# Softmax exponentials per head, with accumulated sums, in a fused cross attention, Mamba-2 and cross attention kernel on eight cores

## The chip, the cores and the metric

The kernel runs on the 8 cores of one Trainium2 chip, without communication between them. The time is the device time in microseconds of the slowest core; smaller is better. Each core has five engines with a queue of instructions each: TensorE (PE; PEld is its weight load), VectorE (DVE), ScalarE (ACT), GpSimd (POOL) and SyncE (SP, which issues most of the DMAs). They meet through semaphores only, and each runs its queue in order.

## What is computed

Input x is 4 x 1024 tokens of 256 features, ctx 4 x 77 tokens of 256. Two layers follow each other; the first one is what the change touches:

```python
# layer 0: cross attention, 16 heads of 64, 77 keys, then layer norm
scores = einsum('bqhd,bkhd->bhqk', q, k) / sqrt(64)
scores = where(mask, -inf, scores)
out = einsum('bhqk,bkhd->bqhd', softmax(scores), v) @ Wo + bo
h = layer_norm(x + out)
# layer 1: Mamba-2 block (causal convolution, softplus step, decays,
# scan over tokens, gate with silu(z), RMS norm), then cross attention, 8 heads
```

## The kernel before

A core has one batch row and one half of its 1024 tokens. It works on tiles of 128 tokens, eight per core: four tiles of the first half, of which only the scan's state is wanted (the state is kept or cleared by `bounds`), and four whole tiles whose output is stored. After a prologue that loads the weights and joins them (queries with keys, values with output weights), every engine runs a list `steps` of blocks with a lag each: in pass i a block with lag n works on tile i - n. `run_steps` writes this out, so the order of a list is the order of that engine's queue. Passes 0 to 8 use `steps`, passes 9 to 12 `last_steps`, where no tile enters any more. In one pass i:

- scores of tile i (PE `scores0`, L1113): three groups of 6, 6 and 4 heads into PSUM banks 0, 1 and 2 (6 x 77 = 462 columns, 4 x 77 = 308), with the mask added by a third matmul;
- softmax of tile i: VectorE takes the largest of each head and subtracts it (`s0_shift_first`, `s0_shift_rest`, L753 and L759) into the buffer sc0, which frees the bank; ScalarE takes three exponentials in place (`s0_exps_first`, `s0_exps_rest`, L557); VectorE sums (`s0_sums`, L865), sets the sums of wholly masked heads (L867), takes the reciprocal (L869) and normalises (`s0_norm`, L874);
- attention output of tile i-1: PE turns the probabilities (`turn_probs0`, and the third part inside `attend0`), ScalarE copies them (`p0_move`, `p0_move_last`, L563 and L566), PE multiplies with the values (L1139); then the layer norm: `y0_add` (L787), `y0_square` on ScalarE (L600), `y0_scale` on VectorE (L797) and GpSimd (L435, L437: reciprocal root), `y0_norm` (L802);
- tile i-2: RMS norm and projections of the Mamba block: `h_square` (ACT L642), `h_scale` (POOL), `hn_norm` (DVE L838), `turn_hn` (PE L1147), `hn_move` (ACT L658), `project_bc`, `project_dt`, `project_in` (PE L1160, L1191; for a whole tile also z, L1181), `conv_in_bc`, `conv_in_x` (ACT L664, L667), `dt_exps` (ACT L680), the softplus as a series of small operations `dt_first` and then between the convolution steps (DVE L899 to L922), the convolution of x on VectorE (`conv_x_first`, `conv_x_rest`, twelve L934) and of B and C on GpSimd (`conv_bc`, L513 and L516); `gate_tanh` (ACT L684) and `gate_in` (DVE L964) for z;
- tile i-3: `turn_x` (PE L1229), `decays` (PE L1242, L1243: running sums of the decay exponents; L1241: C against B), `decay` (ACT L633: their exponentials), `x_weight` (POOL L473), `x_weigh` (ACT L617, eight of 64 columns), or for whole tiles `x_move`, `decays_between`, `seg_exps`, `causal`, `mix`, `x_dt`, `x_tail`;
- tile i-4: `add_state`, `next_state`, and for whole tiles the output of the scan, the gate, `turn_u`, `u_square`, `u_scale`, `project_out`, `x2_add`; tile i-5: the second attention.

The order around the change is written by hand: on ScalarE `gate_tanh` stands ahead of `p0_move_last`, on VectorE `gate_in` stands between the first four convolution steps and the other eight, and `y0_add` behind them. On GpSimd `u_scale` stands ahead of `conv_bc`. dt and the running sums use corners of PSUM bank 2, x of every tile uses bank 6. A group of instructions of one line is listed under that line; L934 is the convolution step of any channel block.

Of the kernel before, what the change touches and what calls it, by code (L numbers as in the profile page):

```python
# [159 lines left out]
def build(nc, a, out):  # L160
    ctx = ExitStack()
    with ctx:
# [46 lines left out]
        mx0, sm0 = sb("mx0", [P, H0]), sb("sm0", [P, H0])  # L209
# [59 lines left out]
        s0_sub = [sem(f"s0_sub{g}") for g in range(3)]  # L269
        s0_exp, s0_sum, s0_fix, s0_rec, s0_prob = (sem(n) for n in ("s0_exp", "s0_sum", "s0_fix", "s0_rec", "s0_prob"))  # L270
# [120 lines left out]
        def _(pool):  # L391
# [354 lines left out]
        def _(dve):  # L746
            def shifted(groups, gs, sc, mx, ready, mxs, sub, turned, value, read):
# [697 lines left out]
```

## Time and profile before

| | before |
|---|---|
| median of 3 runs, us | 279.76 (279.2 to 281.88) |
| the profiled execution, us | 280.51 |
| its span on the slowest core (core 4), us | 278.7 |
| spans of the eight cores, us | 269.8 to 278.7 |
| mean granted TensorE clock of the cores | 0.907 to 0.955 |
| busy: TensorE, weight loads | 238.0 (85%), 183.2 (66%) |
| busy: VectorE, ScalarE, GpSimd | 200.4 (72%), 118.9 (43%), 106.3 (38%) |

The profile is of one execution on its slowest core, times in microseconds from the span's start. A busy TensorE is not one at its peak. In the timeline, "[1.13 <-POOL st L437]" means that the engine stood idle for 1.13 us before this instruction, and what ended that. Passes begin with `h_square` on ScalarE: pass 2 at 69.70, pass 3 at 86.42, pass 4 at 106.24, pass 5 at 123.77, pass 6 at 141.40, pass 7 at 161.09, pass 8 at 181.89, pass 9 at 206.24.

### The profile page before, as it was taken

How to read it: one execution, taken by the hardware profiler on the slowest of the kernel's cores; microseconds unless marked ns; L12 is line 12 of the kernel's file. 1: busy time of each engine (PE TensorE's matmuls, PEld its weight loads, DVE VectorE, ACT ScalarE, POOL GpSimd, SP SyncE). 2: the span in 40 equal slices, each digit the busy share in tenths (PEclk: the TensorE clock that was granted, in tenths of full speed). 3: DMA queues.
4: the chain of work that ended last, by engine and by line, in shares of the span. 5: the costliest groups of instructions: out<-in, count | busy, mean ns of one | idle time of the engine just before them, and what ended most of it. 6: DMA issues, size and time to landing. Idle time of an engine off the chain costs nothing. (4 is left out here: it accounts for less than half of the span.)

```text
span 278.7 us, 3789 instructions; the slowest of 8 cores (269.8 to 278.7 us)
## 1 busy us (share of the span) xinstructions
PE 238.0 (85%) x1153; PEld 183.2 (66%) x1153; DVE 200.4 (72%) x501; ACT 118.9 (43%) x332; POOL 106.3 (38%) x172
## 2 busy tenths in 40 slices
PE   5499959989895997998979969679958989599895
PEld 3498758667773875857757657368826767377683
DVE  5046891257897867989989899884985699865651
ACT  1006310142635545657558456417533644252521
POOL 9100400011343304534455367195668446533200
PEclk9658986999999599999999999968995999979999
DMA  5999500010101001000010000000000000000000
GB/s 100 286 276 300 174 1 0 2 39 1 39 2 39 1 0 40 2 14 25 4 39 1 18 3 0 19 0 4 0 0 0 4 1 0 19 0 22 0 21 19
DMA packets 10660, 10.56 MB, mean 38 GB/s; under 512 B 1808, under 2 KB 10000, under 8 KB 10640
## 3 DMA queue, kind: packets, MB, share of 16 engines
q1 hardware_dynamic: 10208, 9.87, 12.2%
q10 hardware_dynamic: 432, 0.45, 1.0%
q8 instruction: 10, 0.16, 0.2%
q14 instruction: 10, 0.08, 0.1%
HBM read 9.79 MB, written 0.52 MB: 37 GB/s over the span
## 5 line engine op out<-in xcount | busy, mean ns | idle before, releaser
L1139 PE MATMUL ps<-vo,pT 128*128 128x256 f32 (+1 forms) x200 | 47.9, 388 | 1.0 <-ACT pT L563 1.0
L1139 PEld LDWEIGHTS ps<-vo,pT 128*128 128x128 f32 (+1 forms) x200 | 37.6, 195 | 8.5 <-issue 4.0
L934 DVE SCALAR_TENSOR_TENSOR xbc<-raw,cols,xbc 128x128 f32<-128x128 f32 x96 | 37.9, 410 | 1.1 <-ACT xbc L667 1.1
L1122 PE MATMUL ps<-qk,xT 128*128 128x462 f32 (+1 forms) x96 | 37.1, 509 | 0.6 <-DVE qk L983 0.6
L1160 PEld LDWEIGHTS ps<-hnT,w_in 128*128 128x128 f32 x180 | 23.7, 208 | 6.5 <-ACT hnT L658 5.3
L1160 PE MATMUL ps<-hnT,w_in 128*128 128x128 f32 x180 | 25.6, 296 | 1.7 <-ACT hnT L658 1.4
L557 ACT ACTIVATE sc<-sc 128x462 f32<-128x462 f32 (+1 forms) x32 | 16.4, 527 | 24.8 <-DVE sc L759 24.3
L1122 PEld LDWEIGHTS ps<-qk,xT 128*128 128x128 f32 x96 | 18.0, 191 | 13.3 <-issue 11.0
L435 POOL TENSOR_SCALAR st<-st 128x1 f32<-128x1 f32 x24 | 5.8, 243 | 53.9 <-ACT junk L600 31.3
L513 POOL TENSOR_TENSOR bc_part<-raw,cols 128x128 f32<-128x128 f32 (+1 forms) x24 | 13.4, 557 | 20.3 <-ACT xbc L667 19.1
L759 DVE TENSOR_TENSOR sc<-ps,mx 128x462 f32<-128x462 f32 (+1 forms) x32 | 17.9, 559 | 2.3
L516 POOL TENSOR_TENSOR xbc<-xbc,bc_part 128x128 f32<-128x128 f32 (+1 forms) x24 | 18.6, 777 | 1.9
L753 DVE TENSOR_REDUCE mx<-ps 128x6 f32<-128x462 f32 (+1 forms) x32 | 17.6, 550 | 1.8 <-PE ps L1126 1.0
L667 ACT ACTIVATE xbc<-raw,cols 128x128 f32<-128x128 f32 x44 | 18.7, 484 | 0.5
L520 POOL TENSOR_TENSOR xb<-xb,rv 128x256 f32<-128x256 f32 x8 | 5.9, 734 | 32.9 <-DMA xb<-in_x 32.9
L563 ACT COPY pT<-ps 128x512 f32<-128x512 f32 (+1 forms) x28 | 12.8, 489 | 8.2 <-PE ps L1132 8.1
L1132 PE MATMUL ps<-ident,sc 128*128 128x128 f32 (+1 forms) x100 | 15.3, 286 | 0.8 <-DVE vo L983 0.5
L1132 PEld LDWEIGHTS ps<-ident,sc 128*128 128x128 f32 (+1 forms) x100 | 12.3, 146 | 5.3 <-issue 2.7
L437 POOL TENSOR_TENSOR st<-st,mhalf 128x1 f32<-128x1 f32 x24 | 13.2, 549 | 2.0
L874 DVE TENSOR_TENSOR sc<-sc,sm 128x1232 f32<-128x1232 f32 x8 | 13.4, 1670 | 0.1
L1109 PE MATMUL ps<-wo,vz 128*128 128x256 f32 (+1 forms) x34 | 10.6, 487 | 2.9 <-DVE vz L1043 2.9
L1266 PE MATMUL ps<-wqT,seg 128*128 128x64 f32 x64 | 11.0, 345 | 2.1 <-DVE seg L832 2.1
(173 smaller groups left out, 484.8 us busy)
## 6 DMA issues: line engine op xcount, KB each, us to landing
w_in<-in_in_proj SPq DMA_DIRECT2D x1, 1288.0 KB, 16.9
wk<-in_Wk SPq DMA_DIRECT2D x4, 256.0 KB, 10.0
wqT<-in_WqT SPq DMA_DIRECT2D x1, 1024.0 KB, 11.2
xT<-in_xT SPq DMA_DIRECT2D x8, 128.0 KB, 2.2
wv<-in_Wv SPq DMA_DIRECT2D x1, 1024.0 KB, 9.3
wo<-in_Wo SPq DMA_DIRECT2D x1, 1024.0 KB, 13.0
xb<-in_x SPq DMA_DIRECT2D x8, 128.0 KB, 2.2
w_out<-in_out_proj SPq DMA_DIRECT2D x1, 512.0 KB, 12.0
```

The lines of the kernel that those rows point to most:

```text
L513: pool.tensor_tensor(bc_part[:, 0:c - JB, :], raw[:, JB:c, k - 1:k - 1 + P], cw[:, JB:c, k - 1:k].to_broadcast([P, c - JB, P]), ALU.mult). ...
L516: pool.tensor_tensor(x, x, bc_part[:, 0:c - JB, :], ALU.add).then_inc(bc_tap[k], 1)
L557: return act.activation(sc[:, h0 * SK:h1 * SK], sc[:, h0 * SK:h1 * SK], ACT.Exp)
L667: e = act.activation(xbc[:, t % 3, j, :], raw[:, j, HALO:], ACT.Identity, bias=cb[:, j:j + 1], scale=cw[:, j, HALO:TAPS])
L753: dve.tensor_reduce(mx[:, h0:h1], ps[g][:, 0:(h1 - h0) * SK].rearrange("p (h k) -> p h k", k=SK), axis=AX_X, op=ALU.max).then_inc(mxs[g], 1)
L759: dve.tensor_tensor(sc[:, h0 * SK:h1 * SK].rearrange("p (h k) -> p h k", k=SK), ps[g][:, 0:(h1 - h0) * SK].rearrange("p (h k) -> p h k", k ...
L874: dve.tensor_tensor(s, s, sm0[:, :].unsqueeze(2).to_broadcast([P, H0, SK]), ALU.mult).then_inc(s0_prob, 1)
L934: i = dve.scalar_tensor_tensor(x, raw[:, j, k - 1:k - 1 + P], cw[:, j, k - 1:k], x, ALU.mult, ALU.add)
L1122: pe.matmul(ps[g][:, 0:w], xT[:, k, :], qk0[:, k, h0 * SK:h0 * SK + w], start=(k == 0), stop=False)
L1132: m = pe.transpose(dst[0:rows, i * P:(i + 1) * P], sc[:, k * P:k * P + rows], ident[:, :])
L1139: m = pe.matmul(acc, pT[0:rows, k, :], vo[0:rows, k * D:(k + 1) * D], start=(k == 0), stop=(k == len(kts) - 1))
L1160: m = pe.matmul(ps[6 + g][:, c:c + P], w_in[:, k, DI + j * P:DI + (j + 1) * P], hnT[:, k, :], start=(k == 0), stop=(k == KD - 1))
```

## The change

The first attention's subtractions go. VectorE takes the largest negated (`s0_most`), and ScalarE takes one exponential per head straight out of the PSUM bank, with that number as its bias and the sum accumulated beside it: 16 instructions per tile instead of three, in three blocks of 6, 6 and 4 heads. The separate sum goes. The banks are now freed by the exponentials. The rest are orders and banks: `decays` and `decay` come early in the pass, right behind `add_state` and `hn_move`; dt and the running sums move to bank 5 and x of tiles 0 to 5 to bank 1, with the waits that this needs; C against B becomes a block of its own (`cross`); `turn_x` comes ahead of `attend0` and `turn_u` behind `project_in`; on ScalarE `gate_tanh` stands behind `p0_move_last`, the third block of exponentials and `u_square`; on VectorE fixing the sums and normalising stand between `y0_scale` and `y0_norm`; on GpSimd `x_weight` stands ahead of `conv_bc`.

```diff
-        mx0, sm0 = sb("mx0", [P, H0]), sb("sm0", [P, H0])
+        mx0, sm0 = sb("mx0", [P, H0]), sb("sm0", [P, 2, H0])
-        x_ps, z_ps, inter_ps = ps[6], ps[7], ps[7]
+        x_ps = [ps[1] if t < TILES - 2 else ps[6] for t in range(TILES)]
+        z_ps, inter_ps = ps[7], ps[7]
-        dt_ps = ps[2][:, 256:256 + HM]
-        cs_ps = ps[2][:, 0:2 * HM]
+        dt_ps = ps[5][:, D:D + HM]
+        cs_ps = ps[5][:, D + HM:D + 3 * HM]
...
 # GpSimd
-                     (u_scale, 4), (conv_bc, 2), (x_weight, 3), (y0_scale, 1), (x_dt, 3), (x_tail, 3), (x2_scale, 4), (x_skip, 3)]
+                     (u_scale, 4), (x_weight, 3), (conv_bc, 2), (y0_scale, 1), (x_dt, 3), (x_tail, 3), (x2_scale, 4), (x_skip, 3)]
...
 # ScalarE
+            def s0_exps(g, t):
+                act.wait_ge(s0_max[g], t + 1)
+                act.wait_ge(p0_turned[2], max(t - 1, 0))
+                for hd in range(*G0[g]):
+                    at = (hd - G0[g][0]) * SK
+                    e = act.activation(sc0[:, t % 2, hd * SK:(hd + 1) * SK], ps[g][:, at:at + SK], ACT.Exp,
+                                       bias=mx0[:, hd:hd + 1], accum_out=sm0[:, t % 2, hd:hd + 1])
+                e.then_inc(s0_exp[g], 1)
...
-            steps = [(conv_silu, 3), (h_square, 2), (s0_exps_first, 0), (hn_move, 2), (s0_exps_rest, 0),
-                     (p0_move, 1), (conv_in_bc, 2), (dt_exps, 2), (u_move, 4), (conv_in_x, 2), (u_square, 4), (gate_tanh, 2),
-                     (p0_move_last, 1), (mask, -1), (x_move, 3), (decay, 3), (b_move, 3), (x_weigh, 3), (y0_square, 1), (x2_square, 4),
+            steps = [(conv_silu, 3), (h_square, 2), (s0_exps_first, 0), (hn_move, 2), (decay, 3), (p0_move, 1), (s0_exps_second, 0),
+                     (conv_in_bc, 2), (dt_exps, 2), (conv_in_x, 2), (u_move, 4), (p0_move_last, 1), (s0_exps_third, 0), (u_square, 4), (gate_tanh, 2),
+                     (mask, -1), (x_move, 3), (x_weigh, 3), (b_move, 3), (y0_square, 1), (x2_square, 4),
                      (seg_exps, 3)]
...
 # VectorE
+            def s0_most(gs, t):
+                for g in gs:
+                    h0, h1 = G0[g]
+                    dve.wait_ge(s0_ready[g], t + 1)
+                    dve.tensor_reduce(mx0[:, h0:h1], ps[g][:, 0:(h1 - h0) * SK].rearrange("p (h k) -> p h k", k=SK),
+                                      axis=AX_X, op=ALU.max, negate=True).then_inc(s0_max[g], 1)
...
             def causal(t):
-                dve.wait_ge(cs_exp, t + 1)
+                dve.wait_ge(g_done, full(t + 1))
...
             def s0_sums(t):
-                dve.reduce_sum(sm0[:, :], sc0[:, t % 2, :].rearrange("p (h k) -> p h k", k=SK), AX_X).then_inc(s0_sum, 1)
...
-            steps = [(from_state, 4), (conv_out, 3), (s0_shift_first, 0), (hn_norm, 2), (gate, 4), (s0_shift_rest, 0),
-                     (next_state, 4), (bound_state, 3), (dt_in, 2), (s0_sums, 0), (dt_first, 2), (s0_norm, 0), (conv_x_first, 2),
-                     (gate_in, 2), (conv_x_rest, 2), (y0_add, 1), (y0_scale, 1), (causal, 3), (x2_add, 4), (y0_norm, 1), (mix, 3),
+            steps = [(from_state, 4), (conv_out, 3), (s0_most_first, 0), (hn_norm, 2), (gate, 4), (s0_most_rest, 0),
+                     (next_state, 4), (bound_state, 3), (dt_in, 2), (dt_first, 2), (conv_x_first, 2),
+                     (gate_in, 2), (conv_x_rest, 2), (y0_add, 1), (y0_scale, 1), (causal, 3), (x2_add, 4), (s0_sums, 0), (s0_norm, 0), (y0_norm, 1), (mix, 3),
                      (xn_norm, 4)]
...
 # TensorE
             def project_dt(t):
-                pe.wait_ge(s0_sub[2], upto(t + 3))
-                if t > 1:
-                    pe.wait_ge(cs_exp, t - 1)
-                    pe.wait_ge(gm_ready, full(t - 1))
-                pe.wait_ge(y_sum, full(t - 1))
+                pe.wait_ge(cs_exp, t)
...
             def turn_x(t):
                 pe.wait_ge(xbc_ready, t + 1)
+                if t < TILES - 2:
+                    pe.wait_ge(s0_exp[1], upto(t + 4))
...
             def decays(t):
                 pe.wait_ge(a_ready, t + 1)
-                pe.wait_ge(dt_step, 2 * upto(t + 2))
+                pe.wait_ge(hnT_ready, upto(t + 2))
...
             steps = [(turn_xn, 5), (mix, 4), (scores0, 0), (turn_probs0, 1), (turn_hn, 2), (add_state, 4),
-                     (project_bc, 2), (project_dt, 2), (turn_u, 4), (project_in, 2), (attend0, 1), (turn_x, 3), (decays, 3), (turn_b, 3),
+                     (decays, 3), (project_bc, 2), (project_dt, 2), (project_in, 2), (turn_x, 3), (turn_u, 4), (attend0, 1), (cross, 3), (turn_b, 3),
                      (project_out, 4), (decays_between, 3), (inherit, 3)]
```

In `last_steps` of ScalarE and TensorE `decay` and `decays` move in the same way, behind `hn_move` and `add_state`; there `gate_tanh` keeps its place.

## Rows read from the trace of the kernel before

**Rows 1.** Windows by pass: us; busy of PE, PEld, DVE, ACT, POOL; PEclk, DMA share, GB/s.

```profile
69.70:86.42 16.72, 15.93 (x87) 12.08 (x84) 14.09 (x46) 8.26 (x23) 5.94 (x12) 1.00 0.06 17
86.42:106.24 19.82, 16.51 (x71) 13.16 (x72) 14.74 (x47) 10.63 (x33) 5.37 (x14) 0.83 0.05 14
106.24:123.77 17.53, 15.94 (x86) 11.86 (x85) 15.75 (x48) 10.63 (x33) 7.64 (x15) 1.00 0.06 17
...
141.40:161.09 19.69, 17.85 (x95) 13.17 (x94) 17.91 (x49) 11.82 (x36) 9.40 (x15) 1.00 0.07 22
```

**Rows 2.** Timeline of one pass: start, us, engine, line, operation, count [idle before].

```profile
105.72 0.48 DVE L802 SCALAR_TENSOR_TENSOR h<-hg,st,rv 128x256 f32<-128x256 f32 x1 [3.42 <-POOL st L437]
...
106.86 0.63 DVE L753 TENSOR_REDUCE mx<-ps 128x6 f32<-128x462 f32 x1
...
109.35 0.62 ACT L658 ACTIVATE hnT<-ps,cols 128x128 f32<-128x128 f32 x2 [0.46 <-PE ps L1147]
...
112.28 0.28 ACT L664 COPY raw<-ps 128x128 f32<-128x128 f32 x1
...
112.99 0.19 ACT L680 ACTIVATE dts<-dts 128x8 f32<-128x8 f32 x1
...
113.80 0.32 DVE L899 TENSOR_SCALAR dts<-dts 128x8 f32<-128x8 f32 x1
...
115.26 1.65 DVE L874 TENSOR_TENSOR sc<-sc,sm 128x1232 f32<-128x1232 f32 x1
...
116.83 0.54 DVE L934 SCALAR_TENSOR_TENSOR xbc<-raw,cols,xbc 128x128 f32<-128x128 f32 x1
...
118.66 0.37 PE L1243 MATMUL ps<-dt_a,after 128*128 128x8 f32 x2
...
119.63 1.75 ACT L617 ACTIVATE dbxt<-ps,ecs 128x64 f32<-128x64 f32 x8
...
120.99 0.42 DVE L787 SCALAR_TENSOR_TENSOR h<-ps,xb 128x256 f32<-128x256 f32 x1
...
123.25 0.48 DVE L802 SCALAR_TENSOR_TENSOR h<-hg,st,rv 128x256 f32<-128x256 f32 x1 [1.13 <-POOL st L437]
```

**Rows 3.** Groups by line and shape: busy us, mean ns | idle before.

```profile
L865 DVE TENSOR_REDUCE sm<-sc 128x16 f32<-128x1232 f32 x8 | 11.5, 1432 | 1.4 <-ACT sc L557 1.4
...
L759 DVE TENSOR_TENSOR sc<-ps,mx 128x462 f32<-128x462 f32 x16 | 10.2, 640 | 1.3
...
L557 ACT ACTIVATE sc<-sc 128x462 f32<-128x462 f32 x16 | 9.4, 590 | 17.1 <-DVE sc L759 16.6
...
L759 DVE TENSOR_TENSOR sc<-ps,mx 128x308 f32<-128x308 f32 x16 | 7.7, 479 | 0.9
...
L557 ACT ACTIVATE sc<-sc 128x308 f32<-128x308 f32 x16 | 7.2, 464 | 7.8 <-DVE sc L759 7.8
...
L658 ACT ACTIVATE hnT<-ps,cols 128x128 f32<-128x128 f32 x16 | 5.0, 363 | 12.1 <-PE ps L1147 12.1
...
L642 ACT ACTIVATION_READ_ACCUMULATOR junk<-h 128x1 f32 x8 | 1.5, 186 | 0.0
```

**Rows 4.** Timeline of TensorE ahead of the stretch at the low clock.

```profile
88.76 0.44 PE L1147 MATMUL ps<-ident,hn 128*128 128x128 f32 x2 [2.42 <-DVE hn L838]
```

**Rows 5.** Timelines of the passes from 141.40 and 181.89, and near the end.

```profile
145.28 1.06 PE L1160 MATMUL ps<-hnT,w_in 128*128 128x128 f32 x8
...
152.56 0.27 ACT L563 COPY pT<-ps 128x128 f32<-128x128 f32 x1 [0.92 <-PE ps L1132]
...
155.18 0.68 DVE L964 SCALAR_TENSOR_TENSOR wk<-wk,ps 128x512 f32<-128x512 f32 x1
...
197.33 0.69 DVE L964 SCALAR_TENSOR_TENSOR wk<-wk,ps 128x512 f32<-128x512 f32 x1 [0.66 <-ACT wk L684]
...
197.60 0.27 ACT L563 COPY pT<-ps 128x128 f32<-128x128 f32 x1 [0.30 <-PE ps L1132]
...
248.34 0.48 DVE L970 SCALAR_TENSOR_TENSOR x<-ps,st,h 128x256 f32<-128x256 f32 x1 [1.79 <-PE ps L1307]
```

More of the change, by code:

```diff
@@ L268, in build @@
         s0_max = [sem(f"s0_max{g}") for g in range(3)]
-        s0_sub = [sem(f"s0_sub{g}") for g in range(3)]
-        s0_exp, s0_sum, s0_fix, s0_rec, s0_prob = (sem(n) for n in ("s0_exp", "s0_sum", "s0_fix", "s0_rec", "s0_prob"))
+        s0_exp = [sem(f"s0_exp{g}") for g in range(3)]
+        s0_fix, s0_rec, s0_prob = (sem(n) for n in ("s0_fix", "s0_rec", "s0_prob"))
         p0_turned = [sem(f"p0_turned{g}") for g in range(3)]
@@ L735, in _ @@
             p0_move(0)
-            s0_exps_rest(1)
-            run_steps(SECOND, [s for s in steps[early:] if s[0] not in (s0_exps_rest, p0_move)], whole_only, carried_only)
+            s0_exps_second(1)
+            s0_exps_third(1)
+            run_steps(SECOND, [s for s in steps[early:] if s[0] not in (s0_exps_second, s0_exps_third, p0_move)], whole_only, carried_only)
             run_steps(REST, steps, whole_only, carried_only)
-            last_steps = [(h_square, 2), (xn_move, 5), (conv_silu, 3), (hn_move, 2), (u_square, 4), (conv_in_bc, 2), (dt_exps, 2), (conv_in_x, 2),
-                          (gate_tanh, 2), (u_move, 4), (s1_exps, 5), (x_move, 3), (decay, 3), (b_move, 3),
+            last_steps = [(h_square, 2), (xn_move, 5), (conv_silu, 3), (hn_move, 2), (decay, 3), (u_square, 4), (conv_in_bc, 2), (dt_exps, 2), (conv_in_x, 2),
+                          (gate_tanh, 2), (u_move, 4), (s1_exps, 5), (x_move, 3), (b_move, 3),
                           (x2_square, 4), (seg_exps, 3), (p1_move, 5)]
@@ L1053, in _ @@
             moves(range(VO_FILL, QK1_FILL))
-            s0_shift_first(1)
+            s0_most_first(1)
             moves(range(QK1_FILL, VO1_FILL))
             moves(range(VO1_FILL, FILLS))
-            s0_shift_rest(1)
-            run_steps(SECOND, [s for s in steps if s[0] not in (s0_shift_first, s0_shift_rest)], whole_only, {next_state})
+            s0_most_rest(1)
+            run_steps(SECOND, [s for s in steps if s[0] not in (s0_most_first, s0_most_rest)], whole_only, {next_state})
             run_steps(REST, steps, whole_only, {next_state})
@@ L1235, in decays, with cross @@
                 pe.wait_ge(a_ready, t + 1)
-                pe.wait_ge(dt_step, 2 * upto(t + 2))
+                pe.wait_ge(hnT_ready, upto(t + 2))
                 pe.wait_ge(cs_exp, t)
+                pe.wait_ge(uT_ready, JX * full(t - 1))
+                pe.wait_ge(o_ready, full(t - 2))
+                pe.matmul(cs_ps[:, 0:HM], tri[:, :], dt_a_t, start=True, stop=True)
+                pe.matmul(cs_ps[:, HM:], after[:, :], dt_a_t, start=True, stop=True).then_inc(cs_done, 1)
+            def cross(t):
+                pe.wait_ge(xbc_ready, t + 1)
+                pe.wait_ge(s0_exp[2], upto(t + 4))
                 pe.wait_ge(gm_ready, full(t))
                 pe.wait_ge(y_sum, full(t))
-                if t >= PRE:
-                    pe.matmul(g_ps, xbc[:, t % 3, JB, :], xbc[:, t % 3, JC, :], start=True, stop=True)
-                pe.matmul(cs_ps[:, 0:HM], tri[:, :], dt_a_t, start=True, stop=True)
-                pe.matmul(cs_ps[:, HM:], after[:, :], dt_a_t, start=True, stop=True).then_inc(cs_done, 1)
+                pe.matmul(g_ps, xbc[:, t % 3, JB, :], xbc[:, t % 3, JC, :], start=True, stop=True).then_inc(g_done, 1)
             def turn_b(t):
@@ L1383, in _ @@
             run_steps(REST, steps, whole_only, carried_only)
-            last_steps = [(turn_xn, 5), (mix, 4), (turn_hn, 2), (add_state, 4), (project_bc, 2), (project_dt, 2),
-                          (project_in, 2), (scores1, 5), (turn_u, 4), (turn_x, 3), (decays, 3), (turn_b, 3),
+            last_steps = [(turn_xn, 5), (mix, 4), (turn_hn, 2), (add_state, 4), (decays, 3), (project_bc, 2), (project_dt, 2),
+                          (project_in, 2), (scores1, 5), (turn_u, 4), (turn_x, 3), (cross, 3), (turn_b, 3),
                           (project_out, 4), (decays_between, 3), (turn_probs1, 5), (inherit, 3), (attend1, 5)]
```

62 lines of the change are left out of this document (35 added, 27 removed).

## The prediction

> **What bounds the kernel now.** The busy shares of the whole span (VectorE 72%, ScalarE 43%, TensorE 85%) are means over unlike stages and name no engine, so I cut the span at each h_square of ScalarE into passes [rows 1]. From 106.24 to 123.77 VectorE is busy 15.75 of 17.53 us and ScalarE 10.63. The pass before it takes 19.82 at a granted clock of 0.83, which is part of it at 1.2 GHz instead of 2.4; the pass from 141.40 takes 19.69. The timeline of one pass [rows 2] then shows who waits: from y0_norm at 105.72 to y0_norm at 123.25 VectorE stops once for long, 1.13 us behind GpSimd's y0_scale, and is back to back otherwise. So these passes go at VectorE's pace, and ScalarE has room. Passes 9 to 12 hold no scores of the first attention; the exponentials change nothing there.
>
> **What goes and what comes.** VectorE loses per tile the subtractions, 0.64 + 0.64 + 0.48 = 1.76, and the sum of 1.43 [rows 3]: 3.2 us in 17.5. ScalarE loses two exponentials of 0.59 and one of 0.46 and gets 16, each with a read of the accumulator behind it. The price of one such head decides nearly everything, and no row shows it. By the nearest rows [rows 3]: 128 columns out of PSUM with one per-partition operand took 363 ns (hn_move). A column costs (590 - 464)/154 = 0.82 ns, so 77 columns take 363 - 51 x 0.82 = 321 ns. Two hn_moves together take 0.62 [rows 2] although each lasts 0.36, so neighbours overlap by 0.1; the accumulator read lasts 186 ns and overlaps in the same way. A head thus holds ScalarE for 0.32 - 0.1 + 0.19 - 0.1 = about 0.32 us. From below: x_weigh's eight of 64 columns take 1.75 [rows 2], some 0.2 apart, 0.214 for 77, if the read cost nothing. From above: 0.32 + 0.19 = 0.51, if nothing overlaps. I take 0.32: six heads 1.92, four 1.28, sixteen 5.1 in place of some 1.4 of ScalarE's time.
>
> The Trainium skill ("ScalarE: Activation LUTs", What ACT_TABLE_LOAD costs) puts an ACTIVATE with a pointer bias at about 280 ns plus 0.833 ns a column, and the overlap of neighbours at 93 ns. By it a head would be 0.344 - 0.093 + 0.094 = 0.345, and the sum below 2.2 us higher, an estimate; it speaks against cutting one exponential in sixteen.
>
> **A plain pass (4 and 5), walked from y0_norm = 0.** The first maximum ends where it did, at 1.77 (106.86 + 0.63 against 105.72) [rows 2]. Six heads: 1.8 to 3.72. hn_move, queued behind them, 0.62: 4.34 (it ended at 4.25 before). Now ScalarE's next instruction is decay, a new wait: TensorE's four small matmuls of decays (0.37 for the second pair, about as much for the first, and a hand-off) come only behind hn_move, so cs_done is there at 5.1 and decay ends at 5.34. What waits meanwhile is p0_move, the second six heads, conv_in_bc and dt_exps. p0_move's two copies of 512 columns, about 0.5 each (0.59 for 462, neighbours overlapping): 6.3. Six heads: 8.2. conv_in_bc to dt_exps 0.71 (112.28 to 112.99): 8.9; dt_exps and hand-off 0.25: 9.17. Before, dt_exps came at 7.27. VectorE is through with maxima, hn_norm, next_state and dt_in by about 7, so it now stands idle two microseconds: its saved 3.2 us are not work on the path any more. From there dt_first takes 1.46 (113.80 to 115.26), the twelve convolution steps 4.16 (116.83 to 120.99): 14.8. I add 0.45, because these steps now lie beside GpSimd's conv_bc, where the first step of the old pass took 0.54 while the twelve run 0.35 apart: 15.25. Without that cost it would be 0, were all of them slowed it would be 1.5. y0_add to y0_norm holds 2.26 - 1.13 = 1.13 of work: 16.4. In the old gap of 1.13 now stand two small operations (0.45) and the normalisation, 1.45 alone (1.65 in the row beside GpSimd): 18.3. Old 17.53, so +0.75 in each of passes 4 and 5. The gap is filled, but the work put there is longer than the gap.
>
> **The other passes.** Pass 0 has nothing beside it: behind the first maximum stood three subtractions (1.76), two maxima (1.1), the last exponential (0.46) and the sum (1.43), 4.75, and now stand sixteen heads, 5.1: +0.35, and the value blocks and fills hang behind it. Pass 1: sums and norm (1.9) come into the same gap of 1.1 ahead of y0_norm: +0.8. Pass 2 has no decays (-1.0) and a first maximum 0.7 earlier: 16.6 against 16.72 [rows 1], about -0.2 with the hand-offs. Pass 3: the low clock of 86 to 106 came after TensorE had waited 2.42 us for hn_norm [rows 4]; in the new walk TensorE comes later to this point (its products end at 13.7, the next scores 1.2 after y0_norm), the wait falls under 1 us, and I let the clock stay up: 18.3 against 19.8, -1.5. If it falls as before, +0.5 instead.
>
> Pass 6 is the first with z. On ScalarE gate_tanh moves behind p0_move_last and s0_exps_third, and VectorE's gate_in with eight convolution steps waits for it. TensorE: decays end at 5.1; project_bc to p0_move_last took 7.28 (145.28 to 152.56) [rows 5], paced by TensorE, and turn_x, four matmuls now ahead of attend0, adds 0.6: p0_move_last at 13.0. Its two copies 0.3, four heads 1.28, gate_tanh 0.57: gate_in at 15.2, where it stood at 14.3 (155.18 less 140.88, the y0_norm 0.52 ahead of that pass's h_square at 141.40): +0.9. y0_add moves with it, and the sums and norm add 1.9 - 1.13 = 0.8: +1.7. Pass 7 goes the same way: +0.6 at gate_in and +1.2 for sums and norm ahead of y0_norm and the mixing: +1.8.
>
> Pass 8 has no heads, but the new order: decays (+0.85 with the wait for hn_move) and turn_x (+0.6) stand ahead of attend0, so p0_move_last goes from 197.60 to 199.05; then its copies 0.3 and u_square 0.6, and only now gate_tanh at 200.0, 0.6: gate_in at 200.6 for 197.33 [rows 5], +3.3. GpSimd has u_scale ahead of conv_bc and u_scale waits for the later u_square, so conv_bc slips as far and gives nothing back. Passes 9 to 12: decays moves out from ahead of project_out, whose end VectorE awaited for 1.79 at 248.34 [rows 5]: the matmuls of decays at 1.2 GHz, -0.9. The early decay on ScalarE lies there beside waits of other things, 0.
>
> x_weight ahead of conv_bc and the second sums buffer: 0, as decay comes 4 us earlier and nothing awaits them; the cover is gone only if cs_done were later than conv_in_bc, then conv_bc's start moves with it. The banks: x in bank 1 until pass 8 makes turn_x wait for the second heads (8.2, at the time when project_in ends at 8.3): 0 to +0.5, taken 0. Scores wait for the heads to leave the bank: those end 4 us ahead, 0.
>
> **Sum.** 0.35 + 0.8 - 0.2 - 1.5 + 1.5 + 1.7 + 1.8 + 3.3 - 0.9 = +6.85. The profiled execution took 280.51 around its span of 278.7; it lies 0.75 above the median of 279.76. So 287.4 for that one, 286.6 against the median. I give 287. Some 90 heads lie on the path (16, 6, four times 12, twice 10), so a head at 0.214 takes 9.5 off, one at 0.51 puts 17 on.
>
> **Rivals.** A, not slower: the accumulator reads pass beside the next head, as nothing in the rows forbids; a head costs 0.214 and the sum becomes -2.7: 277. It decides at the head's price: below 0.245 the whole is no slower. For it: x_weigh's spacing. Against: each accumulator read in the trace holds the next instruction for 0.09. B, heads in full series, 0.51: 304. For it: no row has two accumulating instructions in a row, so a read might drain the engine. Against: what follows a read starts before its end. C, gate_in's lateness costs nothing, since y0_add had to wait for attend0 and GpSimd anyway: 0.9, 0.6 and 3.3 go, 282. Against: the row at 120.99 and its like in passes 6 to 8 follow VectorE's own steps, not attend0. D, the clock: TensorE at 1.2 GHz in pass 3 as before (+2) and once more for a like stretch in a later pass (+2): 291. For it: pass 3 has such a stretch now; against: TensorE's new waits are shorter than the 2.42.
>
> **How the numbers follow.** Forecast 0.55, A 0.14, B 0.08, C 0.13, D 0.10. A measurement here tells about 1% from no change: below 277.0 is faster, above 282.6 slower. A splits into 0.07 faster and 0.07 same, C into 0.02, 0.07 and 0.04; of the forecast 0.01 and 0.04 fall so low. Faster 0.10, same 0.18, slower 0.72. The range 277 to 296 leaves out about half of A and most of B; the forecast's own, with the head between 0.28 and 0.38 and the convolution's 0 to 1.5, is 283 to 293.
>
> **What would show it.** In the changed profile: ScalarE's heads about 0.32 apart, six in 1.9; VectorE idle some 2 us ahead of the first operation behind dt_exps in every tile pass, released by ScalarE; y0_norm to y0_norm at about 18.3 in passes 4 and 5; gate_in released by gate_tanh at 15.2 in pass 6 and some 3 us late in pass 8; no idle ahead of y0_norm; the clock at 1.00 through pass 3. Heads 0.25 apart or less would overturn it, as would a gate_in that follows VectorE's own work.

## The result, and the profile after

Median of the kernel after 293.04 us (291.59 to 296.01, 4 runs), of the kernel before on the same chip 280.09 (279.2 to 281.88, 4 runs): ratio 1.0464, 95% interval 1.0419 to 1.0509. It is 4.6% slower. The direction and the range of the prediction hold; its 287.0 is 6 us short. The profiled execution took 292.91 around a span of 291.2 on core 1. ScalarE is busy 144.4 us (118.9 before), VectorE 178.1 (200.4): the work left VectorE as planned, and the time rose.

Each pass, from y0_norm to y0_norm, read off the timelines of all eight cores (out_add is the addition that ends a tile's output):

| pass | before | forecast | after |
|---|---|---|---|
| 2 | 16.7 | 16.6 | 16.7 |
| 3 | 19.0 to 19.8 | 18.3 | 18.3 to 19.4 |
| 4 | 17.5 | 18.3 | 18.3 |
| 5 | 17.6 | 18.4 | 18.4 on four cores, 19.6 to 20.2 on four |
| 6 | 19.7 to 21.0 | 21.4 | 24.4 on five cores, 21.5 on three |
| 7 | 20.1 to 20.7 | 21.9 | 22.4 on five cores, 25.1 to 25.2 on three |
| 8 | 24.1 to 24.7 | 27.6 | 28.5 to 29.9 |
| from there to the last out_add, core 0 | 71.1 | 70.2 | 69.0 |

The timeline of pass 4 after, to set beside [rows 2]: start, duration, engine, line, and in brackets the idle time ahead and who ended it.

```profile
105.40 0.48 DVE L823 SCALAR_TENSOR_TENSOR h<-hg,st,rv 128x256 f32<-128x256 f32 x1 [0.51 <-POOL st L438]
107.20 0.33 ACT L651 ACTIVATE sc<-ps,mx 128x77 f32<-128x77 f32 x1 [0.78 <-DVE mx L791]
107.37 1.12 DVE L859 TENSOR_SCALAR hn<-h,st 128x256 f32<-128x256 f32 x1 [0.20 <-POOL st L438]
...
107.52 0.32 ACT L651 ACTIVATE sc<-ps,mx 128x77 f32<-128x77 f32 x1
...
109.02 0.65 ACT L671 ACTIVATE hnT<-ps,cols 128x128 f32<-128x128 f32 x2
...
113.98 0.19 ACT L693 ACTIVATE dts<-dts 128x8 f32<-128x8 f32 x1
114.20 0.37 DVE L916 TENSOR_SCALAR dts<-dts 128x8 f32<-128x8 f32 x1 [2.56 <-ACT dts L693]
...
120.21 0.41 DVE L808 SCALAR_TENSOR_TENSOR h<-ps,xb 128x256 f32<-128x256 f32 x1
121.75 1.44 DVE L891 TENSOR_TENSOR sc<-sc,sm 128x1232 f32<-128x1232 f32 x1
121.82 1.78 POOL L438 TENSOR_TENSOR st<-st,mhalf 128x1 f32<-128x1 f32 x1
...
123.70 0.48 DVE L823 SCALAR_TENSOR_TENSOR h<-hg,st,rv 128x256 f32<-128x256 f32 x1 [0.51 <-POOL st L438]
```

Heads follow each other by 0.30 (107.20, then 107.52, six until 109.02). VectorE, back to back in [rows 2], now stands idle for 2.56 us until dt_exps (L693), 8.6 us into the pass. At the end the normalisation (L891) takes the gap ahead of y0_norm, and GpSimd's pow (L438, the reciprocal root of y0_scale) beside it takes 1.78; elsewhere it takes 0.55. VectorE is through with 1.44 and still waits 0.51 for GpSimd.

Passes 6 and 8 after, the same core, to set beside [rows 5]:

```profile
146.48 0.44 PE L1166 MATMUL ps<-ident,hn 128*128 128x128 f32 x2 [2.44 <-DVE hn L859]
151.26 3.46 PE L1179 MATMUL ps<-hnT,w_in 128*128 128x128 f32 x16
158.86 0.27 ACT L564 COPY pT<-ps 128x128 f32<-128x128 f32 x1 [1.83 <-PE ps L1150]
160.39 0.60 ACT L697 ACTIVATE wk<-ps 128x512 f32<-128x512 f32 x1
161.03 0.69 DVE L981 SCALAR_TENSOR_TENSOR wk<-wk,ps 128x512 f32<-128x512 f32 x1 [2.84 <-ACT wk L697]
...
207.32 1.97 PE L1157 MATMUL ps<-vo,pT 128*128 128x256 f32 x8 [1.43 <-ACT uT L706]
210.48 0.59 ACT L697 ACTIVATE wk<-ps 128x512 f32<-128x512 f32 x1
211.10 0.69 DVE L981 SCALAR_TENSOR_TENSOR wk<-wk,ps 128x512 f32<-128x512 f32 x1 [5.04 <-ACT wk L697]
211.46 0.61 POOL L514 TENSOR_TENSOR bc_part<-raw,cols 128x256 f32<-128x256 f32 x1
```

gate_tanh (L697) runs behind p0_move_last (L564) and the heads; VectorE waits 2.84 us for it in pass 6 and 5.04 in pass 8, where conv_bc (L514) starts late too. And in pass 6 TensorE, after waiting 2.44 us for hn_norm, needs 3.46 for project_in's sixteen matmuls, which take 2.03 in pass 4. That is the lower of its two clocks, as the windows of these passes show (us; busy of PE, PEld, DVE, ACT, POOL; granted clock; DMA share, GB/s):

```profile
86.04:105.40 19.36, 16.06 (x75) 13.14 (x74) 11.82 (x43) 13.77 (x62) 6.53 (x14) 0.82 0.06 15
105.40:123.70 18.30, 16.59 (x91) 12.32 (x90) 13.51 (x44) 13.56 (x62) 7.62 (x15) 1.00 0.06 16
123.70:143.33 19.63, 17.12 (x88) 12.95 (x87) 13.53 (x44) 13.78 (x62) 7.62 (x15) 0.91 0.06 15
143.33:167.65 24.32, 20.89 (x93) 15.85 (x92) 15.22 (x44) 14.88 (x64) 9.25 (x15) 0.86 0.06 17
```

The two belong together. On core 2, where pass 6 runs at a granted clock of 1.00 and takes 21.5, gate_in comes 14.9 into the pass and waits for gate_tanh for 0.60, not 2.84:

```profile
156.46 0.69 DVE L981 SCALAR_TENSOR_TENSOR wk<-wk,ps 128x512 f32<-128x512 f32 x1 [0.60 <-ACT wk L697]
```

So four suspects stand in the profile: the gate's place, the normalisation's place, the heads ahead of dt_exps, and the clock. The theory going in: the gate and the normalisation are two separate costs paid in full. The rivals are that the clock is the whole excess, or that the heads are.

### The profile page after: what moved, and what is told of

Read it like the earlier page. It is cut to its first block and busy times, and to the rows that moved or that the text cites. A ratio compares the mean times of both kernels' runs of the same rounds, so it can differ in the third digit from the quotient of the medians.

```text
span 291.2 us, 4005 instructions; the slowest of 8 cores (283.8 to 291.2 us)
## 1 busy us (share of the span) xinstructions
PE 245.6 (84%) x1153; PEld 188.9 (65%) x1153; DVE 178.1 (61%) x469; ACT 144.4 (50%) x564; POOL 108.2 (37%) x172
## 3 DMA queue, kind: packets, MB, share of 16 engines
q1 hardware_dynamic: 10208, 9.87, 11.4%
## 5 line engine op out<-in xcount | busy, mean ns | idle before, releaser
L651 ACT ACTIVATE sc<-ps,mx 128x77 f32<-128x77 f32 x128 | 39.8, 346 | 9.9 <-DVE mx L791 9.8
L951 DVE SCALAR_TENSOR_TENSOR xbc<-raw,cols,xbc 128x128 f32<-128x128 f32 x96 | 39.2, 424 | 3.3 <-ACT xbc L680 3.3
L1179 PE MATMUL ps<-hnT,w_in 128*128 128x128 f32 x180 | 31.6, 340 | 0.8 <-ACT hnT L671 0.8
L1179 PEld LDWEIGHTS ps<-hnT,w_in 128*128 128x128 f32 x180 | 29.0, 249 | 1.0 <-ACT hnT L671 1.0
L651 ACT ACTIVATION_READ_ACCUMULATOR sc<-ps,mx 128x1 f32 x128 | 29.0, 226 | 0.0
L514 POOL TENSOR_TENSOR bc_part<-raw,cols 128x128 f32<-128x128 f32 (+1 forms) x24 | 12.4, 515 | 24.7 <-ACT xbc L680 23.5
L438 POOL TENSOR_TENSOR st<-st,mhalf 128x1 f32<-128x1 f32 x24 | 20.6, 857 | 2.0
L564 ACT COPY pT<-ps 128x512 f32<-128x512 f32 (+1 forms) x28 | 13.1, 501 | 10.0 <-PE ps L1150 9.9
L517 POOL TENSOR_TENSOR xbc<-xbc,bc_part 128x128 f32<-128x128 f32 (+1 forms) x24 | 14.4, 599 | 1.9
L791 DVE TENSOR_REDUCE mx<-ps 128x6 f32<-128x462 f32 (+1 forms) x24 | 13.2, 575 | 1.1 <-PE ps L1144 1.0
L1166 PE MATMUL ps<-ident,hn 128*128 128x128 f32 x16 | 4.1, 345 | 11.1 <-DVE hn L859 11.1
L1291 PEld LDWEIGHTS ps<-wqT,seg 128*128 128x128 f32 x64 | 10.8, 262 | 3.8 <-issue 3.8
```

The source lines that it names most:

```text
L438: pool.tensor_tensor(dst, dst, mhalf[:, :], ALU.pow).then_inc(done, 1)
L517: pool.tensor_tensor(x, x, bc_part[:, 0:c - JB, :], ALU.add).then_inc(bc_tap[k], 1)
L564: e = act.copy(pT[:, 4 * g:4 * g + whole, :], bank[:, 0:whole * P].rearrange("p (k n) -> p k n", n=P))
L651: e = act.activation(sc0[:, t % 2, hd * SK:(hd + 1) * SK], ps[g][:, at:at + SK], ACT.Exp, bias=mx0[:, hd:hd + 1], accum_out=sm0[:, t % 2, ...
L791: dve.tensor_reduce(mx0[:, h0:h1], ps[g][:, 0:(h1 - h0) * SK].rearrange("p (h k) -> p h k", k=SK), axis=AX_X, op=ALU.max, negate=True).the ...
L951: i = dve.scalar_tensor_tensor(x, raw[:, j, k - 1:k - 1 + P], cw[:, j, k - 1:k], x, ALU.mult, ALU.add)
```

## The experiments

Ratios are to the kernel before; in brackets the 95% interval. Differences between experiments are between medians of separate runs, on several chips; the kernel before has medians of 279.2 to 281.0 on them. Edits are to the kernel after unless said.

**The gate first** (ScalarE's order):

```diff
-  (u_move, 4), (p0_move_last, 1), (s0_exps_third, 0), (u_square, 4), (gate_tanh, 2),
+  (u_move, 4), (u_square, 4), (gate_tanh, 2), (p0_move_last, 1), (s0_exps_third, 0),
```

> The changed kernel with u_square and gate_tanh put back ahead of p0_move_last on ScalarE. Theory (gate_in's lateness is paid in full in passes 6 to 8): gate_tanh goes at z_done, about 4 us earlier in pass 6, VectorE's 2.84 us of idle time ahead of gate_in there and 5.04 in pass 8 go, and y0_add is then set by attend0; passes 6, 7 and 8 lose about 2.6, 1 and 4 us: 285 to 286 us in place of 293.0. Rival (attend0 and GpSimd hold y0_add back anyway): within 1 us of 293. Rival (the low clock of TensorE in pass 6 is the excess): pass 6 stays above 23 us.

286.28 us, ratio 1.0236 (1.0148 to 1.0324). Pass 8 falls to 25.8 to 26.2; passes 6 to 8 together go on core 0 from 75.5 to 68.4. In its timeline (core 0) gate_in no longer waits in pass 6 and waits 2.13 in pass 8:

```profile
157.69 0.68 DVE L981 SCALAR_TENSOR_TENSOR wk<-wk,ps 128x512 f32<-128x512 f32 x1
...
204.16 0.69 DVE L981 SCALAR_TENSOR_TENSOR wk<-wk,ps 128x512 f32<-128x512 f32 x1 [2.13 <-ACT wk L697]
```

The time falls by 6.8 us, and pass 6 takes at most 21.9 on any core, so both rivals are out: attend0 does not hold y0_add back anyway, and the low clock of pass 6 alone is not the excess. How much of the 6.8 is the gate, at like clocks? Pass 6 goes from 21.5 to 20.8 on the cores that run it at 1.00. Pass 7 takes 20.5 here at 1.00; the kernel after has it at 0.80 to 0.92 on every core, but the fill below brings it to 21.2 at 0.98 to 1.00. Pass 8, at 0.88 and 0.87, goes from 28.5 to 25.8. Together that is 4.1. The rest goes with the low clock, which costs less with the gate first: in pass 6 it adds 2.9 in the kernel after (24.4 at 0.86, 21.5 at 1.00) and 1.1 here (21.9 at 0.84, 20.8 at 1.00).

**The normalisation later, and both**: s0_norm leaves the layer norm for a place behind hn_norm of the next pass; turn_probs0 moves behind turn_hn, so that TensorE does not block on it.

```diff
 # VectorE
-  (hn_norm, 2), (gate, 4), (s0_most_rest, 0),
+  (hn_norm, 2), (s0_norm, 1), (gate, 4), (s0_most_rest, 0),
...
-  (s0_sums, 0), (s0_norm, 0), (y0_norm, 1),
+  (s0_sums, 0), (y0_norm, 1),
 # TensorE
-  (scores0, 0), (turn_probs0, 1), (turn_hn, 2),
+  (scores0, 0), (turn_hn, 2), (turn_probs0, 1),
```

> The changed kernel with s0_norm behind hn_norm of the next pass instead of ahead of y0_norm, and TensorE's turn_probs0 behind turn_hn. Theory (the normalisation is longer than the gap, and it also holds up GpSimd's pow, 1.78 in place of 0.55): pow takes 0.55 again, y0_norm follows y0_scale by about 2.2 instead of 3.5, p0_move slips by some 0.4, so passes 1 to 8 lose 0.7 to 1.0 each: 285 to 287 us. Rival (ScalarE's chain of heads sets the pass, the normalisation only fills a wait): passes 4 and 5 stay at 18.3 and the time at 293.

> Both edits, gate_tanh first and the normalisation later. Theory (two causes at different places): the gains add up, 278 to 281 us, level with the kernel before. Rival (one cause behind both, the clock or the heads): no more than the better of the two alone, about 285.

296.38 us, ratio 1.0598 (1.0521 to 1.0675), and with the gate first 295.39, 1.0510 (1.0412 to 1.0608). Neither forecast held, nor did their rivals: no time is gained. A part of pass 4 of the first (core 1, y0_norm at 101.91):

```profile
104.92 1.43 DVE L891 TENSOR_TENSOR sc<-sc,sm 128x1232 f32<-128x1232 f32 x1
106.40 1.09 PE L1150 MATMUL ps<-ident,sc 128*128 128x128 f32 x8 [0.91 <-DVE sc L891]
108.82 1.07 ACT L564 COPY pT<-ps 128x512 f32<-128x512 f32 x2
...
120.18 0.55 POOL L438 TENSOR_TENSOR st<-st,mhalf 128x1 f32<-128x1 f32 x1
120.83 0.48 DVE L823 SCALAR_TENSOR_TENSOR h<-hg,st,rv 128x256 f32<-128x256 f32 x1 [0.75 <-POOL st L438]
```

The end of the pass did what was expected: pow back at 0.55, y0_norm 2.27 behind y0_add. But p0_move starts 6.9 into the pass instead of 5.1: everything TensorE issues behind turn_probs0 (add_state, decays, project_bc, project_dt) waited for the normalisation. I had priced that at 0.4 and it cost 1.8. Pass 8 loses most, 33 us in place of 28.5 to 29.9, at a granted clock of 0.78 to 0.79 (0.83 to 0.88 in the kernel after). Moved as a whole, the normalisation is on the path at either place; the edit doesn't say yet what the pow costs.

**One exponential per bank** (left out: the other heads' own maxima and all sums):

```diff
-  for hd in range(*G0[g]):
-      at = (hd - G0[g][0]) * SK
-      e = act.activation(sc0[:, t % 2, hd * SK:(hd + 1) * SK], ps[g][:, at:at + SK], ACT.Exp,
-                         bias=mx0[:, hd:hd + 1], accum_out=sm0[:, t % 2, hd:hd + 1])
+  h0, h1 = G0[g]
+  e = act.activation(sc0[:, t % 2, h0 * SK:h1 * SK], ps[g][:, 0:(h1 - h0) * SK], ACT.Exp, bias=mx0[:, h0:h0 + 1])
```

> The changed kernel with one exponential per bank in place of one per head, with the bias of the bank's first head and without sums (sums are set to 1 once): what is left out is the true row maxima of the other heads and the sums. Theory (twelve heads at 0.30 us lie on the path in each pass): six heads in 1.82 become one of about 0.6, dt_exps comes 2.4 us earlier and VectorE's 2.56 us of idle time ahead of dt_first goes; passes 3 to 7 lose 2 to 2.4 each, pass 0 about 3.3: 275 to 279 us. Rival (the heads are hidden, the orders cost the time): less than 4 us, above 289.

282.07 us, ratio 1.0054 (1.0007 to 1.0101): 11 us less than the kernel after, between theory and rival. Passes 0 and 1, with little to hide the heads behind, give 3.4 of it (from the first maximum to the first y0_norm, medians of the cores 37.8 and 34.4). Plain passes (4 and 5, with no z and a clock of 1.00) fall by 1.1 to 1.3, pass 4 to 17.0, not by 2 to 2.4. The reason (core 5, y0_norm at 95.01):

```profile
98.16 0.44 PE L1165 MATMUL ps<-ident,hn 128*128 128x128 f32 x2 [1.08 <-DVE hn L857]
98.64 0.63 ACT L669 ACTIVATE hnT<-ps,cols 128x128 f32<-128x128 f32 x2 [1.18 <-PE ps L1165]
```

hn_move starts 3.63 into the pass with one exponential ahead of it, and 3.62 (109.02 less 105.40) with six. So in a plain pass the first six heads are hidden behind hn_norm and turn_hn; only the second six are paid.

**The normalisation cut by bank.** Since VectorE is idle ahead of dt_first, the two groups of six can be normalised there; only the last four heads stay ahead of y0_norm. With the gate first as a second kernel:

```diff
 # VectorE; sums, reciprocal and product of one bank each
-  (dt_in, 2), (dt_first, 2), (conv_x_first, 2),
+  (dt_in, 2), (s0_norm_first, 0), (s0_norm_second, 0), (dt_first, 2), (conv_x_first, 2),
...
-  (s0_sums, 0), (s0_norm, 0), (y0_norm, 1),
+  (s0_norm_third, 0), (y0_norm, 1),
```

> The changed kernel with sums and normalisation cut by bank: the two groups of six heads are normalised behind dt_in, where VectorE stands idle for 2.56 us, and only the last four heads ahead of y0_norm. Theory (what was put into the gap of 1.13 is 0.7 longer than it and stretches GpSimd's pow from 0.55 to 1.78; ScalarE's second six heads leave VectorE idle elsewhere): y0_norm follows y0_add by 2.2 to 2.4 in place of 3.49, plain passes go to 17.1 to 17.4, seven passes lose about 1.1 each: 284 to 286 us in place of 293.0. Rival (VectorE's idle time is no free room, since the second six heads end only 1 us ahead of dt_exps and everything behind slips): 290 to 293.

> The changed kernel with gate_tanh and u_square ahead of p0_move_last (286.3 us alone) and the normalisation cut by bank. Theory (two separate causes): the gains add up, 277 to 280 us, at or below the kernel before. Rival (with both gone the low clock of TensorE or attend0 holds the passes): 283 to 286.

281.58 us, ratio 1.0066 (1.0023 to 1.0110), 11.5 below the kernel after; with the gate first 274.65, ratio 0.9862 (0.9822 to 0.9903), 1.4% below the kernel before. Both gained more than forecast. Pass 4 of the second (core 1, y0_norm at 95.64):

```profile
102.22 0.64 DVE L890 TENSOR_TENSOR sc<-sc,sm 128x462 f32<-128x462 f32 x1
104.08 0.64 DVE L890 TENSOR_TENSOR sc<-sc,sm 128x462 f32<-128x462 f32 x1
104.64 0.37 DVE L924 TENSOR_SCALAR dts<-dts 128x8 f32<-128x8 f32 x1
112.10 0.48 DVE L890 TENSOR_TENSOR sc<-sc,sm 128x308 f32<-128x308 f32 x1
112.25 0.73 POOL L438 TENSOR_TENSOR st<-st,mhalf 128x1 f32<-128x1 f32 x1
113.08 0.48 DVE L823 SCALAR_TENSOR_TENSOR h<-hg,st,rv 128x256 f32<-128x256 f32 x1 [0.51 <-POOL st L438]
```

The pow shrinks to 0.73, y0_norm follows y0_add by 2.43, and plain passes take 17.45, 0.85 less (1.1 expected: dt_first starts 0.2 later than in the kernel after). That term in six or seven passes is 5 to 6 of the 11.5 us that the cut alone brought. A part of the rest lies in passes 5 to 7: the cut alone takes 58.3 to 62.2 for the three on the eight cores (median 60.7), where the kernel after takes 65.2 to 66.9 (65.8) and the term accounts for 2.6; pass 5 is 17.45 on all eight, with no slow one left. Another part lies in passes 0 and 1, where the first maximum to the first y0_norm takes 35.7 in place of 37.8 (medians). Ahead of turn_hn in pass 5 TensorE waits 1.6 to 1.7 on the eight cores, where it waited 2.4 to 2.5. That this shorter wait keeps the clock up was not tried by itself.

**The heads alone, in the kernel before**: per-head exponentials with sums, out of the shifted scores in SBUF, old orders and banks; VectorE loses the sum of 1.43 and keeps the subtractions.

```diff
-  exps(G0[1], 1, sc0[:, t % 2, :], s0_sub, t + 1)
-  exps(G0[2], 2, sc0[:, t % 2, :], s0_sub, t + 1).then_inc(s0_exp, 1)
+  for hd in range(*G0[g]):
+      s = sc0[:, t % 2, hd * SK:(hd + 1) * SK]
+      e = act.activation(s, s, ACT.Exp, accum_out=sm0[:, hd:hd + 1])
```

> The kernel before with one part of the change alone: one exponential per head with an accumulated sum, out of the shifted scores in SBUF, in the old orders and banks; VectorE keeps the subtractions and loses the sum of 1.43. Theory (ten heads behind hn_move are on the way to dt_exps, the sum was not on the path): s0_exps_rest grows from 1.05 to 3.0, dt_exps slips by 2 to 2.7, plain passes go from 17.5 to 19 to 19.6, in all 291 to 296 us. Rival (VectorE's saving of 1.43 pays for it): 279 to 283.

286.42 us, ratio 1.0248 (1.0205 to 1.0291): between theory and rival. Pass 4 takes 18.65, 1.1 more, not 1.5 to 2.1. Such a head costs less than 0.30 (core 1):

```profile
105.24 0.26 ACT L655 ACTIVATE sc<-sc 128x77 f32<-128x77 f32 x1
105.39 0.19 ACT L655 ACTIVATION_READ_ACCUMULATOR sc<-sc 128x1 f32 x1
105.49 0.26 ACT L655 ACTIVATE sc<-sc 128x77 f32<-128x77 f32 x1
```

0.25 apart; ten instead of two exponentials put dt_exps 1.5 later (8.7 into the pass, 7.27 in [rows 2]), and VectorE's saved sum pays a part: dt_first starts 8.95 into the pass, 0.9 later than in [rows 2]. The heads with accumulated sums, without the other edits, are a loss here.

**The clock**: six matmuls that nobody reads in TensorE's wait ahead of turn_hn.

```diff
+  if t > 1:
+      for _ in range(6):
+          pe.matmul(hn_ps[:, 0:D], ident[:, :], w_in[:, 0, 0:D], start=True, stop=True)
   pe.wait_ge(hn_ready, t + 1)
```

> The changed kernel with six matmuls of 128x256, whose result nobody reads, in TensorE's wait for hn_norm ahead of turn_hn. Theory (TensorE's wait of 1.4 to 2.5 us there is followed by the stretches at a granted clock below 1): the stretches in passes 3, 5 and 6 or 7 go, pass 3 falls from 19.0 to 18.3, pass 6 on the cores with 24.4 to 21.5: 288 to 290 us. Rival (the stretches do not hang on this wait, and the matmuls delay turn_hn or come at the cost of another stretch): 293 or more.

293.01 us, ratio 1.0508 (1.0483 to 1.0534): no gain. But the windows (core 1) show both sides:

```profile
84.00:103.40 19.40, 16.07 (x77) 13.19 (x75) 11.84 (x42) 13.80 (x62) 6.72 (x15) 0.82 0.05 15
103.40:122.70 19.30, 18.95 (x103) 14.55 (x102) 13.53 (x43) 13.67 (x62) 7.63 (x15) 1.00 0.06 15
122.70:141.10 18.40, 18.40 (x101) 14.07 (x99) 13.53 (x43) 13.66 (x62) 7.63 (x15) 1.00 0.06 16
141.10:162.70 21.60, 20.48 (x105) 14.95 (x103) 15.65 (x45) 14.76 (x64) 9.22 (x15) 1.00 0.08 20
162.70:183.90 21.20, 18.73 (x93) 13.15 (x91) 16.48 (x46) 14.51 (x58) 10.33 (x15) 0.98 0.02 7
```

With the wait filled the clock stays at 1.00 in passes 4 to 6, and passes 5 to 7 take 18.4, 21.5 and 21.2 on every core, 4 to 6 us less in all than the kernel after. The low clock there hung on TensorE's wait. In pass 4 (19.1 to 19.4 in place of 18.3), and more so in pass 8 (31.7 in place of 28.7) and in the last passes (71.8 in place of 69.0 from the last y0_norm to the last out_add, core 0), the filling ended later than hn_norm and held turn_hn back; that took the gain away. Pass 3 did not fall (19.0 to 19.4), since the condition t > 1 left its wait unfilled: 1.84 us ahead of turn_hn stayed, and so did the clock of 0.82. The forecast for it was wrong about the edit, and the pass serves as the comparison.

**The decays, in the last passes back where they were**, on the 274.65 kernel: TensorE's `decays` behind turn_x, ScalarE's `decay` behind x_move, in `last_steps` alone (waits for the shared bank go along).

```diff
-  (add_state, 4), (decays, 3), (project_bc, 2), (project_dt, 2),
+  (add_state, 4), (project_bc, 2), (project_dt, 2),
...
-  (turn_u, 4), (turn_x, 3), (cross, 3),
+  (turn_u, 4), (turn_x, 3), (decays, 3), (cross, 3),
```

> The kernel with gate_tanh first and the normalisation cut by bank (274.7 us), with the decays of the last passes (9 to 12 alone) back where they stood before the change, behind turn_x on TensorE and behind x_move on ScalarE. Theory (the early decays give the 2 us between the first out_add and the second, 16.33 before and 14.35 after): that distance goes back to 16.0 to 16.4, about 276.5 us. Rival (the 2 us come from another edit, cross or the banks): the distance stays at 14.4, 274.7 us.

279.71 us, ratio 1.0003 (0.9967 to 1.0040): 5 us slower, more than expected; the distance between the first two out_adds goes to 18.4 to 19.6. Core 1:

```profile
236.43 0.66 PE L1326 MATMUL ps<-ident,wv 128*128 128x128 f32 x4 [3.19 <-DVE wv L908]
238.58 0.57 PE L1271 MATMUL ps<-dt_a,tri 128*128 128x8 f32 x2 [1.05 <-ACT uT L706]
240.00 3.62 PE L1346 MATMUL ps<-w_out,uT 128*128 128x256 f32 x8
```

The wait for u_move (1.05) is my edit's, from the bank of the steps that the change shares. The rest goes with the clock: behind a wait of 3.19, project_out takes 3.62. In the kernel after, the early decays lie ahead of that wait, it is 1.95, and project_out takes 1.97 on core 1:

```profile
257.64 0.66 PE L1315 MATMUL ps<-ident,wv 128*128 128x128 f32 x4 [1.95 <-DVE wv L900]
...
258.85 1.97 PE L1335 MATMUL ps<-w_out,uT 128*128 128x256 f32 x8
```

Six of its cores are like that, with 14.35 between the first two out_adds; on the other two the clock falls behind a like wait, project_out takes 3.62 and the distance is 16.0.

**Three more on the 274.65 kernel**: turn_u ahead of project_in and u_move ahead of conv_in_x again; conv_in_bc and dt_exps ahead of the second six heads, with the second group normalised behind dt_first; and both. The second edit:

```diff
 # ScalarE
-  (p0_move, 1), (s0_exps_second, 0), (conv_in_bc, 2), (dt_exps, 2), (conv_in_x, 2), (u_move, 4),
+  (p0_move, 1), (conv_in_bc, 2), (dt_exps, 2), (s0_exps_second, 0), (conv_in_x, 2), (u_move, 4),
...
 # VectorE
-  (s0_norm_first, 0), (s0_norm_second, 0), (dt_first, 2),
+  (s0_norm_first, 0), (dt_first, 2), (s0_norm_second, 0),
```

> The kernel with gate_tanh first and the normalisation cut by bank (274.7 us), with turn_u put back ahead of project_in on TensorE and u_move ahead of conv_in_x on ScalarE. Theory (in pass 8 attend0 waits 1.43 us for u_move, and u_square and gate_tanh stand behind it): pass 8 falls from 26.2 to about 24.7, 272.5 to 273.5 us. Rival (turn_u now waits for dt_in to free the bank of the steps, which holds project_in back by 0.5 in each pass with a gate): no change or up to 1.5 us slower.

> The kernel with gate_tanh first and the normalisation cut by bank (274.7 us), with conv_in_bc and dt_exps ahead of s0_exps_second on ScalarE and the second group normalised behind dt_first. Theory (the second six heads, 1.82 us, stand on the way to dt_exps and to conv_in_x; only the way to dt_exps gets free): dt_exps comes at 6.9 instead of 8.6, but the first convolution step still waits for conv_in_x at about 10.2; plain passes stay within 17.1 to 17.5, 273 to 275 us. Rival (dt_exps alone sets the pass): plain passes go to 16 to 16.5, 265 to 268 us.

> The last three edits but the late decays together: gate_tanh first, normalisation cut by bank, turn_u ahead of project_in, conv_in_bc and dt_exps ahead of the second six heads. Theory: the two gains add up, 271 to 273.5 us. Rival (one undoes the other through TensorE's order): 274.7 or more.

turn_u: 274.88, 0.9824 (0.9762 to 0.9887), no difference, as its rival said; pass 8 takes 24.1 to 26.1 where it took 25.0 to 26.7, too little to see in the total. dt_exps ahead: 271.60, 0.9698 (0.9626 to 0.9771), 3 us less, more than forecast and less than the rival's; plain passes take 16.8 to 17.1. Both: 271.89, 0.9694 (0.9635 to 0.9754), within the forecast, though the first edit adds nothing that shows. In the timeline of the last (core 1, y0_norm at 94.88) dt_exps comes at 6.75 and dt_first right behind, but conv_in_x only at 8.65, behind the heads:

```profile
101.63 0.19 ACT L693 ACTIVATE dts<-dts 128x8 f32<-128x8 f32 x1
102.03 0.37 DVE L924 TENSOR_SCALAR dts<-dts 128x8 f32<-128x8 f32 x1
103.53 0.61 ACT L677 COPY raw<-ps 128x512 f32<-128x512 f32 x1
```

So the heads' cost moves to the convolution's input. These kernels are about 3% faster than the one before.

## Why the prediction was right in direction and 6 us short

- **The head's price.** Forecast 0.32, measured 0.30 (six heads in 1.82). Rivals A and B fall. The estimate that I had set beside it from the Trainium skill ("ScalarE: Activation LUTs", What ACT_TABLE_LOAD costs), 0.345, is 15% above it.
- **How many heads are on the path.** The step counted all twelve between the maximum and conv_in_bc. The one-per-bank kernel shows that the first six are hidden: hn_move waits for turn_hn as long. What the walk left out is hn_norm, 1.12 long beside GpSimd's state_tail, and turn_hn behind it, which end as late as the six heads.
- **Plain passes.** 18.30 was forecast and measured, but the exact hit is luck, as the terms cancel: dt_exps came 0.6 earlier than walked (8.58 for 9.17), y0_add 0.4 earlier (14.81 for 15.25), and y0_norm 3.49 behind y0_add instead of 3.05. "No idle ahead of y0_norm" was wrong: GpSimd's pow, stretched to 1.78, left 0.51. Cutting the normalisation by bank took 0.85 off a plain pass.
- **Passes 6 to 8, the gate.** As walked, gate_in is released by gate_tanh; on the cores that run pass 6 at 1.00 it comes at 14.9 (15.2 forecast). Rival C, by which this lateness is free, is out. The terms for the gate were 0.9, 0.6 and 3.3, 4.8 in all; at like clocks it is worth 0.7, 0.7 and 2.7, 4.1 in all. What the terms left out is that the late gate makes the low clock dearer, 2.9 for 1.1 in pass 6. In pass 8 the walk left out that turn_u now comes behind project_in: attend0 waits 1.43 for u_move.
- **The clock is the step that failed.** "I let the clock stay up" in pass 3: it fell (0.82), 0 to 1.1 us over the forecast. Rival D, with a chance of 0.10, named this and a further stretch in a later pass, and its 291 lies nearer to the 293.0 than the forecast does. The stretch came, with 2.9 in pass 6 on five cores, 2.7 in pass 7 on the other three, and 1.2 to 1.8 in pass 5 on four. The fill shows these passes at 18.4, 21.5 and 21.2 without it, against 18.4, 21.4 and 21.9 forecast. The reason given against D, that TensorE's new waits are shorter than 2.42, did not hold: ahead of turn_hn they are 2.51, 2.44 and 2.61 in passes 5 to 7 on core 1, where the kernel before has 1.66, 1.77 and 2.03. Of TensorE's wait in pass 3 the step said that it falls under 1 us from 2.42; in the kernel after it is 1.74 ahead of turn_hn and 1.56 more ahead of the early decays:

```profile
88.42 0.44 PE L1166 MATMUL ps<-ident,hn 128*128 128x128 f32 x2 [1.74 <-DVE hn L859]
90.41 0.57 PE L1260 MATMUL ps<-dt_a,tri 128*128 128x8 f32 x2 [1.56 <-issue]
```

- **Passes 9 to 12.** -0.9 forecast, -2.1 measured on core 0. The step priced the decays' own matmuls; what it missed is project_out at the higher clock, 1.97 for 3.29.

The forecast's sum was +6.85; the profiled executions differ by 12.4. On core 0, whose passes are in the table, the difference from the first y0_norm to the last out_add is +9.9: plain passes as forecast, passes 6 to 8 at +11.4 where +6.8 was forecast. On the slowest cores, 4 before and 1 after, it is +12.3; core 1 has the low clock in pass 5 as well. For passes 0 and 1 the sum had +1.15; the first maximum to the first y0_norm takes 0.8 more (medians of the cores, 37.0 and 37.8).

What stays open is why the low clock strikes passes 5 and 7 on some cores and pass 6 on others: ahead of turn_hn in pass 5 all eight cores wait 2.4 to 2.5, and four of them keep a clock of 1.00. That the cut normalisation leaves fewer such stretches goes with its shorter waits there, but is not shown to come from them.

## What to carry to other kernels

Work taken off the busiest engine is worth what the next engine in the chain leaves of it: 25 us more on ScalarE, in an order that makes other engines wait for it, outweighed 22 us less on VectorE; with the gate first and the normalisation cut, the same exponentials come out 1.4% ahead. Put new work where the same change opens an idle stretch (normalising the first twelve heads ahead of dt_first), not where the old profile had one, and keep the engine that others wait for on short operations first (the gate, dt_exps). Where TensorE gets a longer wait, price the matmuls behind it at the lower clock as well.

## What the runs showed of the hardware

- An exponential of 77 columns with an accumulated sum took 0.30 out of PSUM with a bias per partition (0.35 and a read of 0.23, overlapping) and 0.25 out of SBUF without one; which of the two differences it is was not tried apart.
- GpSimd's pow of one column takes 0.55 alone, 0.73 beside a product of 308 columns on VectorE that started just ahead of it and 1.78 beside such a one of 1232 columns: it ends only after VectorE's does. hn_norm takes 0.35 alone, 1.12 when it starts with GpSimd's state_tail (1.04) and 0.64 when that is half done. The Trainium skill ("Trainium Architecture — The Big Picture", What this means for kernel authors) says that VectorE and GpSimd share one pair of ports to SBUF under an exclusive lock, not a split of the bandwidth. These rows agree: the one waits for the other's whole instruction.
